# First mixture of experts with tokens sorted by expert through DRAM

## The chip, the cores and the metric

The kernel runs on one core of one Trainium2 chip. The metric is the device time of one launch in microseconds. The core has five engines with queues of their own: TensorE (PE in the rows, its weight loads PEld), VectorE (DVE), ScalarE (ACT), GpSimd (POOL) and SyncE (SP, which only issues DMAs here). They meet through semaphores alone.

## The reference

The input `x` has 8 batches of 256 tokens with 128 features, 2,048 tokens in all. Two layers follow, each an attention over a context and a mixture of experts; each adds to `x`. The part that changes is the first mixture of experts:

```python
x = x + L0_xattn(layernorm(x), ctx, ctx, ...)     # relative scores, 16 heads of 8
x = x + L0_ffn(layernorm(x), Wr, W1, W2, W3)
x = x + L1_xattn(layernorm(x), ctx, ctx, ...)
x = x + L1_ffn(layernorm(x), ...)                 # 16 experts, 2 chosen, one shared

def L0_ffn(x, Wr, W1, W2, W3):                    # 8 experts, 2 chosen, hidden 192
    gate_logits = xf @ Wr
    w, idx = top_k(gate_logits, 2)
    w = softmax(w)
    comb = sum(w * one_hot(idx, 8))               # (token, expert)
    h = einsum('nc,ech->neh', xf, W1)
    g = einsum('nc,ech->neh', xf, W3)
    y = einsum('neh,ehc->nec', silu(h) * g, W2)
    return einsum('nec,ne->nc', y, comb)
```

All of it is float32. Six of eight terms of the last sum are zero for each token.

## The kernel before

The activations `X` stay in SBUF as 16 tiles of 128 tokens. Four stages follow one another, each a block of five instruction streams: `relative_attention` (from line 76), `experts` for the first layer (from line 1314), `attention` (line 711) and `experts` for the second layer. The order in each engine's stream is written out by hand. A stage's streams are Python generators: `next(ahead["vector"])` in one stage issues the next piece of the following stage at that place, so that the next stage's opening runs in the shadow of the one before.

**First attention.** For each of 8 batches and each of 4 groups of 4 heads (`g`), ScalarE copies products with the relative table to `qe`; SyncE writes them to a DRAM tensor `rel` (`rows_out`, line 187) and reads them back skewed (`rows_in`, line 197) into `tr`. `rel` has two halves, taken by even and odd batches; behind each row stand 128 columns of mask values (`mask_rows`, line 168). VectorE's `scores` (L342) adds `tr` and finds row maxima, GpSimd's `less_max` (L271) subtracts them, TensorE transposes (L600), ScalarE takes exponentials (L470), TensorE weighs the values (L616) and turns the result (L625), VectorE's `output` (L354 to L361) adds it to `X`. SyncE issues the loads of the experts' weights during batch 5 (`next(ahead["sync"])`, line 237; L1450 to L1454). The opening of the experts (statistics, router, weights of the first 512 tokens) stands in batches 6 and 7.

**First experts.** Four chunks of 512 tokens. Each chunk goes through all 8 experts: their 8 x 192 hidden columns are 12 blocks of 128. For each of the 48 (chunk, block) pairs TensorE computes gate and up products in float32r, each as three passes over split operands (L1822), scaled inputs first having been made by a spread of the token's weight (L1817), VectorE (L1624), ScalarE (L1740) and GpSimd (L1495). ScalarE takes a tanh (L1721), VectorE multiplies twice (L1631, L1637), and TensorE adds the block to the output in plain fp32 (L1857):

```python
def product(to, which, i, x, signal):
    for n, (wp, xp) in enumerate(((0, 0), (1, 0), (0, 1))):
        ins = nc.tensor.matmul(to, parts[:, which, wp, i, :], x[:, xp, :], start=(n == 0), stop=(n == 2))
...
    nc.tensor.matmul(acc[:], Wd[:, i, :], hid[:, n % (LAG + 1), :], start=(i == 0), stop=(i == blocks - 1))
```

In the last chunk the opening of the second attention (loads L792 to L798, its first projections L1125, GpSimd's memsets L850 to L856) is issued ahead between blocks.

**Second attention.** `statistics` (L875) and `normalize` (L888) of batch b + 2 stand inside batch b; GpSimd's stream has the inverse deviation (L829) and the biases (L838, L843). The second experts repeat the form of the first with 16 experts of 64.

## Time and profile before

| | |
|---|---|
| median of 3 runs | 675.64 us (675.3 to 680.23) |
| the profiled execution | 679.29 us, of which its span 677.4 us |
| busy in the span | PE 597.3 us (88%), DVE 489.7 (72%), ACT 391.7 (58%), POOL 260.2 (38%) |
| mean granted TensorE clock | 0.972 |
| HBM read, written | 34.70 MB, 30.41 MB |
| DMA packets on SyncE's queue | 88,576, 72.91 MB |

The shares are means over stages that differ, so they do not say what bounds one of them. The page's slices of the span show two kinds: in the first third the DMA engines are nine tenths busy or more, later hardly at all; TensorE is nine tenths busy in nearly all slices of the last two thirds. The chain that ended last lies wholly within the second experts in this profile (574 to 674 us), so the earlier stages have to be read from the windows, the groups by line and the timeline.

### The profile page before, as it was taken

How to read it: one execution, taken by the hardware profiler on the slowest of the kernel's cores; microseconds unless marked ns; L12 is line 12 of the kernel's file. 1: busy time of each engine (PE TensorE's matmuls, PEld its weight loads, DVE VectorE, ACT ScalarE, POOL GpSimd, SP SyncE). 2: the span in 40 equal slices, each digit the busy share in tenths (PEclk: the TensorE clock that was granted, in tenths of full speed). 3: DMA queues.
4: the chain of work that ended last, by engine and by line, in shares of the span. 5: the costliest groups of instructions: out<-in, count | busy, mean ns of one | idle time of the engine just before them, and what ended most of it. 6: DMA issues, size and time to landing. Idle time of an engine off the chain costs nothing. (4 is left out here: it accounts for less than half of the span.)

```text
span 677.4 us, 11653 instructions
## 1 busy us (share of the span) xinstructions
PE 597.3 (88%) x3488; PEld 392.8 (58%) x3488; DVE 489.7 (72%) x1473; ACT 391.7 (58%) x788; POOL 260.2 (38%) x221
## 2 busy tenths in 40 slices
PE   2788798888888788999999979999999997999997
PEld 1356566656656554555555646666666654667764
DVE  5376666776786768687876767788778864788764
ACT  1667576776766443334334557778877763554552
POOL 6144454644656465232333430100012040554543
PEclk9789899999999979999999999999999998999999
DMA  9899989889899030000000101111041100000000
GB/s 268 233 338 309 307 258 297 274 270 299 279 330 295 27 106 1 0 1 0 1 1 0 23 17 40 40 41 31 11 118 32 33 1 8 29 0 17 17 6 25
DMA packets 89788, 74.25 MB, mean 110 GB/s; under 512 B 5456, under 2 KB 86224, under 8 KB 89728
## 3 DMA queue, kind: packets, MB, share of 16 engines
q1 hardware_dynamic: 88576, 72.91, 35.8%
q8 instruction: 30, 0.49, 0.3%
q0 software_dynamic: 144, 0.52, 0.2%
q14 instruction: 30, 0.25, 0.1%
q10 hardware_dynamic: 1008, 0.08, 0.1%
HBM read 34.70 MB, written 30.41 MB: 96 GB/s over the span
## 5 line engine op out<-in xcount | busy, mean ns | idle before, releaser
L271 POOL TENSOR_TENSOR a_Tm<-a_T,a_rowmax 128x512 f32<-128x512 f32 x64 | 94.3, 1473 | 95.1 <-DVE a_rowmax L342 94.8
L1822 PE MATMUL bank<-m_s_xparts,m_s_parts 128*128 128x512 f32 x360 | 123.9, 470 | 1.3 <-PEq L1307 0.9
L916 DVE TENSOR_REDUCE a_nmax<-bank 128x2 f32<-128x512 f32 x128 | 87.5, 696 | 16.6 <-PE bank L1141 15.3
L1038 ACT ACTIVATE a_PT<-bank 128x512 f32<-128x512 f32 x128 | 73.5, 611 | 35.8 <-PE bank L1158 35.5
L1721 ACT ACTIVATE m_s_tanh<-bank 128x512 f32<-128x512 f32 x84 | 50.3, 598 | 73.1 <-PE bank L1822 71.7
L1631 DVE SCALAR_TENSOR_TENSOR m_s_gated<-m_s_tanh,bank 128x512 f32<-128x512 f32 x84 | 57.4, 683 | 45.0 <-ACT m_s_tanh L1721 44.9
L1822 PEld LDWEIGHTS bank<-m_s_xparts,m_s_parts 128*128 128x128 f32 x360 | 68.1, 195 | 37.4 <-issue 26.0
L1857 PE MATMUL bank<-m_s_hid,m_s_Wd 128*128 128x512 f32 x168 | 88.0, 609 | 0.2 <-POOL m_s_hid L1504 0.2
L342 DVE CUSTOM_DVE_ANT_0 a_T<-bank,a_tr 128x128 f32<-128x128 f32 (+1 forms) x256 | 75.5, 352 | 11.3 <-PE bank L591 9.5
L462 ACT COPY a_qe<-bank 128x512 f32<-128x512 f32 x96 | 55.1, 595 | 36.5 <-PE bank L580 29.3
L1495 POOL TENSOR_TENSOR m_s_xsparts<-m_s_xs,m_s_xsparts 128x512 fp32r<-128x512 f32 x32 | 41.0, 1282 | 75.4 <-ACT m_s_xsparts L1740 75.4
L1158 PE MATMUL bank<-a_qm,a_kmask 128*128 128x256 f32 x256 | 62.6, 327 | 1.7 <-DVE a_qm L925 1.1
L470 ACT ACTIVATE a_PT<-bank 128x512 f32<-128x512 f32 x96 | 54.5, 606 | 11.5 <-PE bank L600 10.6
L1504 POOL TENSOR_TENSOR m_s_hid<-m_s_scaled,m_s_bcS 128x512 f32<-128x512 f32 x32 | 41.2, 1293 | 49.7 <-DVE m_s_scaled L1642 43.1
L600 PE MATMUL bank<-identity,a_Tm 128*128 128x128 f32 x384 | 53.7, 276 | 7.2 <-ACT a_PT L470 5.6
L1158 PEld LDWEIGHTS bank<-a_qm,a_kmask 128*128 128x128 f32 x256 | 42.0, 190 | 26.8 <-issue 17.2
L1141 PE MATMUL bank<-a_kmask,a_qst 128*128 128x512 f32 x128 | 54.0, 423 | 3.1 <-DVE a_nmax L916 2.1
L600 PEld LDWEIGHTS bank<-identity,a_Tm 128*128 128x128 f32 x384 | 44.5, 141 | 17.1 <-POOL a_Tm L271 7.0
L580 PE MATMUL bank<-a_ErM,a_qst 128*128 128x512 f32 x96 | 42.9, 469 | 9.3 <-DVE a_kst L325 4.6
L591 PE MATMUL bank<-a_kmask,a_qst 128*128 128x512 f32 x96 | 39.2, 463 | 7.2 <-DVE a_rowmax L342 7.1
L325 DVE SCALAR_TENSOR_TENSOR a_qst<-bank,a_bqR,a_high 128x256 fp32r<-128x256 f32 x32 | 14.0, 479 | 42.9 <-ACT a_high L437 42.9
L1175 PE MATMUL bank<-a_PT,a_vaug 128*32 128x256 f32 x512 | 41.5, 402 | 1.4 <-ACT a_PT L1038 1.4
(158 smaller groups left out, 1120.4 us busy)
## 6 DMA issues: line engine op xcount, KB each, us to landing
relative_scores<-a_qe SPq DMA_DIRECT2D x32, 512.0 KB, 5.1
a_tr<-relative_scores SPq DMA_DIRECT2D x32, 512.0 KB, 5.8
relative_scores<-a_qe SPq DMA_DIRECT2D x32, 256.0 KB, 4.8
a_tr<-relative_scores SPq DMA_DIRECT2D x32, 256.0 KB, 4.0
a_kmask<-a_kst SPq DMA_DIRECT2D x64, 128.0 KB, 3.8
relative_scores<-a_mask SPq DMA_DIRECT2D x8, 512.0 KB, 6.6
a_ctxT<-in_ctxT_dram SPq DMA_DIRECT2D x16, 128.0 KB, 4.0
out_dram<-X SPq DMA_DIRECT2D x4, 256.0 KB, 2.3
```

Of the source, the lines that this page charges most:

```text
L271: nc.gpsimd.tensor_tensor(Tm[:, g % 2, :, c], T[:, g % 2, :, c], rowmax[:, g % 2, t, :].unsqueeze(2).to_broadcast([P, HH, P * (t + 1)]), A ...
L342: ins = nc.vector.tensor_tensor_reduce(out=T[:, g % 2, hh, c], in0=src[:, k * n:k * n + n], in1=tr[:, g, hh, c], scale=1.0, scalar=LOWEST, ...
L462: nc.scalar.copy(to, src).then_inc(ring_read, 1)
L470: nc.scalar.activation(to, ttb[(g + f) % 2][:].rearrange("p (h i) -> p h i", i=P), ACT.Exp, scale=SCALE).then_inc(pt_ready, 1)
L600: ins = nc.tensor.transpose(ttb[(g + f) % 2][:, hh * P:hh * P + P], Tm[:, g % 2, hh, f * P:f * P + P], ident[:])
L916: nc.vector.tensor_reduce(nmax[:, g % 2, f // 2, c:c + QUAD + 1:QUAD], score_bank(u, f)[:].rearrange("p (h j) -> p h j", j=S), AX.X, ALU.m ...
L1038: nc.scalar.activation(PT[:, g % 2, f].rearrange("p j i -> p (j i)"), stb[f % 2][:], ACT.Exp, scale=SCALE).then_inc(pt_ready, 1)
L1141: nc.tensor.matmul(score_bank(G * b + g, f)[:], qst[:, p, g, t * P:t * P + P], kmask[p][:, 2 * k:2 * k + 2, g, :], start=True, stop=True). ...
L1158: ins = nc.tensor.matmul(stb[f % 2][:, jt * S:jt * S + S], kmask[p][:, f, g, jt * P:jt * P + P], qm[:, g % 2, :], start=True, stop=True)
L1631: nc.vector.scalar_tensor_tensor(gated[:, n % 2, :], tanh[:, n % 2, :], 1.0, gate_bank[n % 2][:], ALU.add, ALU.mult).then_inc(gated_ready, 1)
L1822: ins = nc.tensor.matmul(to, parts[:, which, wp, i, :], x[:, xp, :], start=(n == 0), stop=(n == 2))
L1857: nc.tensor.matmul(acc[:], Wd[:, i, :], hid[:, n % (LAG + 1), :], start=(i == 0), stop=(i == blocks - 1)).then_inc(hid_used, 1)
```

## The change

The dense first experts are replaced by a new function `routed_experts`. Each half of 1,024 tokens (two chunks of 512) is routed as a whole: each token has two slots, sorted by expert, each expert's slots padded to whole tiles of 128; 23 tiles hold any division. Ranks come from products with a triangular matrix and a matrix of ones. GpSimd scatters the normalized rows to their slots in DRAM by indirect DMAs, 128 rows of 512 bytes each. SyncE loads two tiles a step; TensorE turns them, multiplies by gate and up weights of the tile's expert in one plain fp32 product of 384 columns (the expert's offset read from a register), turns the 192 hidden columns in two halves, multiplies by the down weights (two plain products of 128 columns); SyncE stores the results to a second DRAM tensor. GpSimd gathers each token's two rows by indirect DMAs, and VectorE adds them to `X` with their weights. The slots lie in the half of the relative scores that even batches use, so `rel` becomes two tensors with tiles of 128 rows outermost. The routing of the first half is issued inside batches 3 to 7 of the first attention, its 16 scatters inside batch 7; the second half's routing and scatters stand in the first steps of the experts. Batches 0 to 3 are gathered and summed in the experts' last steps, batches 4 to 7 inside the second attention. The load of the gate and up weights moves from batch 5 to the end of SyncE's stream of the first attention.

```diff
-                    sp.dma_start(
-                        rel[p, HH * g:HH * g + HH, :, S:PITCH].rearrange("h (t i) l -> i (h t) l", i=P),
-                        mask[:].unsqueeze(1).to_broadcast([P, HH * IT, P])).then_inc(mask_rows_out[p], 16)
+                    for t in range(IT):
+                        sp.dma_start(
+                            rel[p][t, HH * g:HH * g + HH, :, S:PITCH].rearrange("h i l -> i h l"),
+                            mask[:].unsqueeze(1).to_broadcast([P, HH, P])).then_inc(mask_rows_out[p], 16)
...
-                        rel[p, HH * g:HH * g + HH, P * t:P * t + P, l0:S].rearrange("h i l -> i h l"),
+                        rel[p][IT - 1 - t, HH * g:HH * g + HH, :, l0:S].rearrange("h i l -> i h l"),
...
             scores_ahead(0, 0)
+            next(ahead["sync"])
...
-                if b == B - 3:
-                    next(ahead["sync"])
+            next(ahead["sync"])
...
+            SHARED = ((0, 3), (3, 0), (5, 0), (7, 0), (7, 1), (7, 2), (7, 3))
...
-                    if g == 1 and b >= B - 2:
+                    if (b, g) in SHARED:
...
+            SHARED = {(3, 0): 1, (4, 0): 1, (4, 2): 1, (5, 0): 1, (6, 0): 1, (6, 2): 1,
+                      (7, 0): 1, (7, 1): 2, (7, 3): 1}
+            FINAL = {(3, 0): 2, (5, 0): 4, (7, 1): 6}
...
+            LENT = {(4, 10): 1, (4, 14): 2, (6, 10): 3, (6, 14): 4, (7, 14): 5}
...
+            def lend(b, n):
+
+                if (b, n) in LENT:
+                    pe.wait_ge(ring_read, FILLS * b + n - 1)
+                    next(ahead["tensor"])
...
+    E, HID, HALF = 8, 192, 96
+    TILES = (2 * P * PART + (P - 1) * E) // P
+    STEPS = [(h, j, min(2, TILES - j)) for h in range(PARTS) for j in range(0, TILES, 2)]
...
+    def gather(pool, b):
+        h = b // 4
+        if b % 4 == 0:
+            for r in range(2):
+                steps = [s for s in range(N) if STEPS[s][0] <= h and s % 2 == r]
+                pool.wait_ge(y_out[r], 16 * len(steps))
+            pool.wait_ge(gather_ready, h + 1)
+        after(pool, x_new, b - 1)
+        for t in range(IT):
+            k = IT * (b % 4) + t
+            for j in range(2):
+                nc.gpsimd.indirect_dma_start(
+                    fetched(b)[:, t, j, :], None, slots_out[0:TILES * P * (h + 1), :],
+                    bass.IndirectOffsetOnAxis(index[h][:, j, k:k + 1].bitcast(U32), 0)).then_inc(y_in[b % 2], 16)
+    def combine(dve, b):
+        h = b // 4
+        dve.wait_ge(y_in[b % 2], 16 * 2 * IT * (b // 2 + 1))
+        for j in range(2):
+            for t in range(IT):
+                k = IT * (b % 4) + t
+                ins = nc.vector.scalar_tensor_tensor(tokens(X, b, t), fetched(b)[:, t, j, :], weight[h][:, j, k:k + 1],
+                                                     tokens(X, b, t), ALU.mult, ALU.add)
+            if j == 0:
+                ins.then_inc(added, 1)
+                dve.wait_ge(added, b + 1)
+        ins.then_inc(x_new, 1)
...
+        def load(s):
+            h, j, n = STEPS[s]
+            if j == 0:
+                sp.wait_ge(scattered, 16 * 2 * PART * (h + 1))
+            after(sp, turned_full, s - LOADS + 1)
+            sp.dma_start(xt[:, s % LOADS, 0:n, :], slots_of(TILES * h + j, n)).then_inc(x_in[s % LOADS], 16)
+        def store(s):
+            h, j, n = STEPS[s]
+            sp.wait_ge(ys_ready, s + 1)
+            r = P * (TILES * h + j)
+            sp.dma_start(slots_out[r:r + P * n, :].rearrange("(n p) d -> p n d", p=P),
+                         ys[:, s % 2, 0:n, :]).then_inc(y_out[s % 2], 16)
+        for s in range(LOADS):
+            load(s)
+        for s in range(N):
+            if s >= 1 and s + LOADS - 1 < N:
+                load(s + LOADS - 1)
+            if s >= 3:
+                store(s - 3)
+            if s in ahead_at["sync"]:
+                next(ahead["sync"])
+        for s in range(N - 3, N):
+            store(s)
...
+        def scatter(h, ks):
+            if h:
+                pool.wait_ge(scattered, 16 * 2 * PART * h)
+            else:
+                for g in range(G):
+                    pool.wait_ge(*programs["relative_read"][g])
+            pool.wait_ge(index_ready, h + 1)
+            for k in ks:
+                for j in range(2):
+                    nc.gpsimd.indirect_dma_start(
+                        slots, bass.IndirectOffsetOnAxis(target[h][:, j, k:k + 1].bitcast(U32), 0),
+                        xn[:, PART * h + k, :], None).then_inc(scattered, 16)
+        yield
+        inverse_deviation(0)
+        yield
+        inverse_deviation(1)
+        yield
+        scatter(0, range(0, 2))
+        yield
+        inverse_deviation(2)
+        for k in range(2, PART, 2):
+            scatter(0, range(k, k + 2))
+            yield
+        inverse_deviation(3)
+        scatter(1, range(PART))
+        gather(pool, 0)
+        gather(pool, 1)
+        next(ahead["gpsimd"])
+        next(ahead["gpsimd"])
+        next(ahead["gpsimd"])
+        gather(pool, 2)
+        gather(pool, 3)
...
+        def hidden(s):
+            for i in range(STEPS[s][2]):
+                n = first[s] + i
+                g = products[n % 3]
+                dve.wait_ge(tanh_ready, n + 1)
+                after(dve, hid_ready, n - 1)
+                nc.vector.scalar_tensor_tensor(gated[:, n % 2, :], tanh[:, n % 4, :], 1.0, g[:, 0:HID],
+                                               ALU.add, ALU.mult).then_inc(gated_ready, 1)
+                dve.wait_ge(gated_ready, n + 1)
+                after(dve, hT_full, s - 1)
+                nc.vector.tensor_tensor(hid[:, s % 2, i, :], gated[:, n % 2, :], g[:, HID:2 * HID], ALU.mult
+                                        ).then_inc(hid_ready, 1)
...
+        for s in range(N):
+            hidden(s)
+            if s == 2:
+                choose(3)
+            if s == 3:
+                shares(3)
+            if s == 4:
+                places(1)
+                owners(1)
+            if s in COMBINE:
+                combine(dve, COMBINE.index(s))
+            if s in ahead_at["vector"]:
+                next(ahead["vector"])
...
+        def up(s):
+            h, j, _ = STEPS[s]
+            pe.wait_ge(xT_ready, s + 1)
+            for i in range(STEPS[s][2]):
+                n = first[s] + i
+                after(pe, hid_ready, n - 2)
+                nc.tensor.matmul(products[n % 3][:, 0:ROW], xT[:, s % 3, i * P:i * P + P],
+                                 W[:, bass.ds(owned[h][j + i], ROW)], start=True, stop=True).then_inc(up_full, 1)
...
+                for j in range(2):
+                    c = (2 * i + j) * P
+                    ins = nc.tensor.matmul(y[:, i * P:i * P + P], hidT[:, s % 2, c:c + P],
+                                           Wd[:, bass.ds(owned[h][first_tile + i] + j * D, D)],
+                                           start=(j == 0), stop=(j == 1))
...
+        for s in range(N):
+            if s == N // PARTS:
+                load_owners(1)
+            up(s)
+            if s + 2 < N:
+                turn(s + 2)
+            if s == 1:
+                turn_input(3)
+            if s == 2:
+                logits(3)
+            if s == 4:
+                ranks(1)
+            if s >= 1:
+                turn_hidden(s - 1)
+            if s >= 2:
+                down(s - 2)
...
+        routed["gather"](pool, 4)
+        routed["gather"](pool, 5)
...
+            if b in (2, 3):
+                routed["gather"](pool, b + 4)
...
+            if b >= 4:
+                routed["combine"](dve, b)
+            dve.wait_ge(routed["x_new"], b + 1)
...
-    rel = nc.dram_tensor("relative_scores", [2, H, S, PITCH], F32).ap()
+    rel = [nc.dram_tensor(f"relative_scores{p}", [IT, H, P, PITCH], F32).ap() for p in range(2)]
...
+        steps = dict(combine=(15, 17, 20, 22), sync=(8, 23), vector=range(15, 23), scalar=range(17, 24),
+                     tensor=range(17, 24))
```

## Rows read from the trace of the kernel before

**Rows 1.** Windows by stage: busy us (count) per engine, clock, DMA share, GB/s.
```profile
0.00:220.00 220.00, 174.44 (x1219) 121.26 (x1220) 148.01 (x649) 142.44 (x281) 112.34 (x91) 0.96 0.94 289
220.00:236.00 16.00, 12.05 (x126) 8.45 (x126) 12.38 (x66) 7.47 (x14) 7.75 (x6) 1.00 0.08 29
236.00:393.70 157.70, 146.47 (x524) 84.49 (x525) 117.51 (x261) 65.37 (x127) 62.06 (x53) 0.96 0.06 16
393.70:574.20 180.50, 165.92 (x1236) 110.95 (x1236) 139.04 (x310) 128.48 (x283) 30.15 (x35) 0.99 0.13 33
574.20:677.40 103.20, 98.40 (x384) 67.62 (x384) 72.72 (x187) 47.89 (x84) 47.93 (x38) 0.98 0.06 17
```

**Rows 2.** Groups by line, 236 to 393.7 us: count | busy, mean ns.
```profile
L1822 PE MATMUL bank<-m_s_xparts,m_s_parts 128*128 128x512 f32 x144 | 56.2, 500 | 0.4 <-POOL m_s_parts L1484 0.3
L1857 PE MATMUL bank<-m_s_hid,m_s_Wd 128*128 128x512 f32 x96 | 51.5, 620 | 0.0
...
L1631 DVE SCALAR_TENSOR_TENSOR m_s_gated<-m_s_tanh,bank 128x512 f32<-128x512 f32 x48 | 32.8, 683 | 26.1 <-ACT m_s_tanh L1721 26.1
...
L1721 ACT ACTIVATE m_s_tanh<-bank 128x512 f32<-128x512 f32 x48 | 28.7, 598 | 41.4 <-PE bank L1822 40.9
...
L1477 POOL TENSOR_TENSOR m_s_rstd<-m_s_veps,m_s_half 128x4 f32<-128x4 f32 x3 | 3.0, 1007 | 12.2 <-DVE m_s_veps L1555 12.2
...
L1696 ACT COPY m_s_xnT<-bank 128x512 f32<-128x512 f32 x3 | 1.7, 579 | 0.0
...
L1011 ACT COPY a_xnT<-bank 128x256 f32<-128x256 f32 x2 | 0.7, 374 | 2.3 <-PE bank L1113 2.3
```

**Rows 3.** Chain that ended last: start us, us, what.
```profile
588.31 0.86 PE bank L1857 x2
589.17 1.40 PE bank L1822 x6
...
606.79 0.44 PE bank L1791 x4
```

**Rows 4.** Waits, 236 to 393.7 us: total us, times, longest.
```profile
PEld bank L1822 <- issue: 13.7, 57, 0.3
```

**Rows 5.** Windows, the first attention near its end.
```profile
180.00:200.00 20.00, 17.98 (x142) 12.53 (x143) 13.84 (x67) 14.87 (x30) 10.42 (x10) 1.00 1.02 325
```

**Rows 6.** Timeline of VectorE: start us, us, instruction, [idle before].
```profile
214.90 0.08 DVE L342 DVE_READ_ACCUMULATOR2_ANT a_rowmax<- 128x1 f32 x1
...
220.54 0.29 DVE L342 CUSTOM_DVE_ANT_0 a_T<-bank,a_tr 128x128 f32<-128x128 f32 x1 [1.83 <-DMA a_tr<-relative_scores]
...
231.47 0.19 DVE L1600 TENSOR_TENSOR m_s_cw<-m_s_lg,m_s_top 128x32 f32<-128x32 f32 x1
231.69 0.19 DVE L1601 TENSOR_TENSOR m_s_cw<-m_s_cw,m_s_th 128x32 f32<-128x32 f32 x1
...
235.30 0.42 DVE L361 TENSOR_TENSOR X<-X,a_att 128x256 f32<-128x256 f32 x1
```

**Rows 7.** Timeline of GpSimd, last batch of the first attention.
```profile
213.70 1.04 POOL L271 TENSOR_TENSOR a_Tm<-a_T,a_rowmax 128x512 f32<-128x512 f32 x1 [1.58 <-DVE a_rowmax L342]
...
227.41 1.90 POOL L271 TENSOR_TENSOR a_Tm<-a_T,a_rowmax 128x1024 f32<-128x1024 f32 x1 [0.27 <-DVE a_rowmax L342]
```

**Rows 8.** Groups by line, second attention, VectorE.
```profile
L925 DVE TENSOR_TENSOR a_qm<-bank,a_qst 128x256 fp32r<-128x256 f32 x32 | 13.6, 425 | 17.6 <-PE bank L1148 17.6
```

**Rows 9.** Timeline of SyncE, 185 to 238 us.
```profile
192.80 0.43 SPq L1454 DMA_DIRECT2D m_s_Wu<-in_m_Wu_dram  x1
```

**Rows 10.** DMA issues: count, KB each, median us to landing.
```profile
a_ctxT<-in_ctxT_dram SPq DMA_DIRECT2D x16, 128.0 KB, 4.0
...
a_WoT<-in_WoT_dram SPq DMA_DIRECT2D x1, 64.0 KB, 2.5
```

**Rows 11.** Windows, start of the first experts.
```profile
236.00:256.00 20.00, 16.77 (x52) 10.63 (x53) 13.27 (x26) 8.69 (x17) 11.13 (x10) 0.74 0.30 93
```

**Rows 12.** Timeline of GpSimd, first 24 us.
```profile
1.31 0.75 POOL L243 DMA_DIRECT2D a_qe<-in_ErR_dram  x1 [0.32 <-issue]
```

More of the change, by code:

```diff
@@ L152, in bank_of @@
             return ring[fill % 2]
+        ahead["relative_read"] = [(tr_in[g], 16 * IT * (B - 1)) for g in range(G)]
         block = ctx.enter_context(nc.Block())
@@ L380, in _, with routing @@
             normalize(1, 1)
+            SHARED = {(3, 0): 1, (4, 0): 1, (4, 2): 1, (5, 0): 1, (6, 0): 1, (6, 2): 1,
+                      (7, 0): 1, (7, 1): 2, (7, 3): 1}
+            FINAL = {(3, 0): 2, (5, 0): 4, (7, 1): 6}
+            def routing(b, g):
+                if (b, g) in FINAL:
+                    dve.wait_ge(x_new, FINAL[b, g])
+                for _ in range(SHARED.get((b, g), 0)):
+                    next(ahead["vector"])
             for b in range(B):
@@ L390, in _ @@
                     stack(b + 1, 1 - p, 3)
+                routing(b, 0)
                 scores(b, p, 1)
@@ L393, in _ @@
                     statistics(b + 2, p)
-                elif more:
-                    dve.wait_ge(x_new, 2)
-                    next(ahead["vector"])
+                routing(b, 1)
                 scores(b, p, 2)
+                if begun:
+                    output(b - 1, 1 - p)
                 if further:
                     normalize(b + 2, p)
-                if begun:
-                    output(b - 1, 1 - p)
+                routing(b, 2)
                 scores(b, p, 3)
-                if more and not further:
-                    next(ahead["vector"])
-            next(ahead["vector"])
-            next(ahead["vector"])
+                routing(b, 3)
             output(B - 1, 1)
@@ L508, in _ @@
                 exps(b, 0, third)
+                if b in (3, 5):
+                    next(ahead["scalar"])
                 if more:
-                    relative(b + 1, 1, range(3))
+                    relative(b + 1, 1, two)
+                    if b in (3, 5):
+                        next(ahead["scalar"])
+                    relative(b + 1, 1, third)
                 if begun:
@@ L515, in _ @@
                 exps(b, 1, two)
+                if b in (4, 6):
+                    next(ahead["scalar"])
                 if more:
@@ L519, in _ @@
                 if more:
+                    if b in (3, 5, 6):
+                        next(ahead["scalar"])
                     relative(b + 1, 3, two)
@@ L530, in _ @@
                     chunk(b + 2, 1)
+            next(ahead["scalar"])
+            next(ahead["scalar"])
             oT(B - 1, 0)
@@ L716, in sb, with attention @@
+def attention(nc, ctx, X, ident, bank, d, ahead, routed):
     def sb(name, shape, dt=F32, during=ctx):
```

432 lines of the change are left out of this document (410 added, 22 removed).

## The prediction

> **What bounds the kernel now.** I read the table of stages first [rows 1]. It cuts the profiled execution into the first attention (to 236 us), the first experts (157.7 us), the second attention (180.5 us) and the second experts (103.2 us). The span is 677.4 us, 679.29 us with what lies around it; that is 3.65 us over the median of the runs shown, 675.64.
>
> In the first experts TensorE is busy 146.5 of 157.7 us, VectorE 117.5, and DMA all but idle [rows 1]. The groups by line [rows 2] say why: 48 blocks of 128 hidden columns, each over 512 tokens, for all eight experts. The chain [rows 3] gives clean prices at full clock: six float32r passes 1.40 us, two passes of a plain fp32 product of 512 columns 0.86 us (so 1.68 ns a column), four transposes 0.44 us. The 48 blocks need about 48 x (1.40 + 0.86) = 108 us of it. The waits [rows 4] add short gaps of 0.24 us before weight loads (13.7 us in 57). So the stage is bound by TensorE's work.
>
> The first attention is bound by DMA: its share is 1.02 in 180 to 200 us [rows 5], and VectorE's scores of the last batch wait 1.83 us for the relative rows [rows 6]. Only its last 16 us have idle DMA engines [rows 1]; there the order is VectorE's scores, GpSimd's subtraction, transposes, products. GpSimd's subtractions end at 229.3 us (227.41 + 1.90) [rows 7], the stage at 235.7 (235.30 + 0.42) [rows 6], so 6.4 us of other work follow the last of them.
>
> **The change, part by part.** Tokens are sorted into tiles of 128 per expert. Each half of 1,024 tokens has a fixed 23 tiles, 46 in all, worked in 24 steps of two.
>
> TensorE's work. A tile costs one product of 384 columns (384 x 1.68 = 0.645 us), two of 128 (0.43) and three transposes (0.33), from [rows 3]: 1.41 us, x 46 = 64.6 us. Weights are addressed by a register, which no row shows. From below it costs nothing, as issue runs beside the array; from above a 0.24 us gap like those of [rows 4] at each of three products, 33 us. I take 0.1 us a tile, 4.6 us, near the low end, since those gaps stand at weight loads that wait, not at addresses. Together 69.2 us.
>
> Other engines per tile. ScalarE: a tanh of 192 columns (0.33 by the 598 ns of 512 in [rows 2]) and its shares of three copies (0.37/2 + 0.58/2 + 0.37/2 by the copies of 256 and 512 columns there): 0.99 us. VectorE: two passes of 192 columns; 683 ns for 512 [rows 2] and 425 for 256 [rows 8] make 0.36 each, 0.75 with the gap. Both fit under 1.5 us a tile, so TensorE stays the bound inside the pipeline.
>
> Start. A load of slots (0.43 us to issue [rows 9], 4.0 to land as a 128 KB load in [rows 10]), two transposes, a copy and the first product give 6 us. The granted clock averages 0.74 of the 2.4 GHz level in the stage's first 20 us today [rows 11], so much of them ran at 1.2 GHz; I add 2 us for that.
>
> Routing of the second half lies inside the pipeline. VectorE's chained small operations start 0.22 us apart [rows 6]: choosing is some 3.2 us, places and owners (some 23 of them) 5.3. VectorE's slack of two steps (3.0 - 1.5 us in each) swallows about 2.9 us of each lump; I charge 3 us in all.
>
> Scatters and gathers. GpSimd issues 64 indirect DMAs of 128 rows of 512 bytes, 32 each way; no row shows one. Call the time that one holds GpSimd c. The nearest from below is its own plain DMA of 128 rows, 0.75 us [rows 12]. From above, if GpSimd were held until landing, 2.5 us as the 64 KB load WoT [rows 10]. I take c = 1.2, nearer the row of the same queue, with something for reading the list of row numbers.
>
> The Trainium skill's page "DMA: Bandwidth & Descriptors", section "Anatomy of one DMA — SWDGE (gpsimd) path", gives each such DMA a fixed 2.0 us plus its bytes, 2.15 us for 64 KB by my estimate; if that all fell on GpSimd, the sum below would give 674 us. It also says that most of it is the write's receipt, and the 0.75 us for which the plain one holds GpSimd agrees [rows 12].
>
> *Second half's scatter.* Its row numbers are ready at about 8 + 3 + 4 x 3.0 + 4.5 = 27.5 us of the stage (steps of 3.0 us). Sixteen DMAs at 1.2 us, 2 us to land, then the load (4.4): 53 us. TensorE wants those slots for the transposes in step 10, at 8 + 3 + 30 + 1.4 = 42.4. Stall: 10 us. SyncE's stores queue behind that load, and ScalarE behind the stores, so nothing slips past it.
>
> *Reading 23 owners* into TensorE's registers before step 12: 2 us, bounds 0 and 6.
>
> *Gathers.* From step 12 on, step s starts at 8 + 3 + 10 + 2 + 3s = 23 + 3s. The first gather needs step 11's store, issued in step 14 (65 us) and landed 3 us later, then four DMAs and 2 us: 74.8. VectorE comes to it after step 15's hidden values, at 70.5, waits 4.3, sums and takes statistics (2.1): 6.4 us, 3.5 after 2.9 us of slack. The third is queued on GpSimd behind two inverse deviations and the second attention's memsets (5.6 us) and lands at 95.2 where VectorE wants it at 89.0; with what follows, 8.1 less the slack, 5.2 us. Together 8.7.
>
> *End.* The second attention's opening on TensorE (some ten products of 256 columns, two of 128, four transposes: 5.3 us) and the last step's drain, 1.5.
>
> Stage: 6 + 2 + 69.2 + 3 + 10 + 2 + 8.7 + 5.3 + 1.5 = 107.7 us against 157.7: **50.0 us less**.
>
> First attention. The 1.5 MB of expert weights are now issued after the last batch instead of before it [rows 9]; at 325 GB/s [rows 5] that is 4.8 us of the bound resource, of which I credit 3. Eight more issues of mask rows carry the same bytes and hide behind them (8 x 0.43 = 3.4 us if not). Routing of the first half (some 11 us of VectorE over batches 3 to 6) lies in 72 us of idle VectorE [rows 1]; if that cover failed, it would show whole. In the last batch the cover is gone. GpSimd does four subtractions of 3 us (1.04 + 1.90) [rows 7] and between them scatters. VectorE's scores of the first group end at 215.0 (214.90 + 0.08) [rows 6], 212.0 with the credit; places (3.4 us) hold the first scatter until 215.4. Then come 4c, 3.0, an inverse deviation of 2.2 (its power 1.01 [rows 2], the other three operations less), 4c, 3.0, 4c, 3.0: the last subtraction ends at 240.9 and the stage 6.6 later, at 247.5 instead of 235.9: **11.6 us more**, credit included.
>
> Second attention. Four batches take their sums there: 4 x 1.2 us on VectorE, which is busy 139 of 180 us where TensorE is busy 166 [rows 1], and eight gathers on a GpSimd that is mostly idle: **3 us more**, between 0 and 8. Second experts: nothing changes.
>
> **Sum.** 679.29 - 50.0 + 11.6 + 3 = 643.9 for an execution like the profiled one; less the 3.65 us, **640 us**. One microsecond of c is worth 12 (the scatters ahead of the last subtraction) + 16 + 4 + 4 = 36 us. So c = 0.75 gives 624 and c = 1.7 gives 658.
>
> **Rivals.** *Slower: GpSimd's descriptors set the end.* Place: the last batch, the second scatter, the gathers. At c = 2.5 the sum is 640 + 1.3 x 36 = 687 us; it decides from c = 2.35. For it: a scatter has a list to read and two addresses a row. Against: the plain DMA of as many rows takes 0.75 us [rows 12]. Chance 0.09.
>
> *No gain.* Either GpSimd is held through most of the transfer, c = 2.1, a little under the landing of [rows 10]: 640 + 0.9 x 36 = 672 us. Or every register-addressed product drains the queue, 33 instead of 4.6 us: 668. Nothing in the rows excludes either; both need a price far from the nearest row. I give 660 to 682 us a chance of 0.13, most of it the first.
>
> The first of these is what the fixed cost in the Trainium skill (the page and section named above) would do if the issuer bore it; what the section says of the receipt speaks against that.
>
> *Faster than forecast.* Scatters at 0.75 us and addresses free: 624 - 4.6, and the routing lumps hidden too (-3), the credit whole (-2): 614. For it: everything stalled here is stalled on c. Below 620: chance 0.16.
>
> *Forecast*, 620 to 660: chance 0.62.
>
> **How the numbers follow.** About 1% (669 and 682 us) is what a measurement of this kernel can tell from no change. Faster has 0.16 + 0.62 and half of the no-gain case, 0.84; the same 0.06; slower 0.10. The range of 8 in 10 runs from 606 to 672: it takes the forecast, most of the faster case and half of no gain.
>
> **What would show it.** In the changed profile: indirect DMAs on GpSimd near 1.2 us each; the product of 384 columns near 0.65 us and steps of 2.8 to 3.0 us; one gap of TensorE of some 10 us about 45 us into the experts, ended by a DMA; VectorE waiting for gathers; the first attention ending near 247 us with GpSimd's subtraction as the last releaser; the experts' stage near 108 us. Wrong it would be if c is over 2 us, if TensorE shows issue gaps at every register-addressed product, or if the first attention, not only its last batch, grows.

## The result and the profile after

The changed kernel takes 660.86 us (median of 4 runs, 658.59 to 663.53) against 676.43 of the kernel before in the same session: a ratio of 0.9733, 95% interval 0.9698 to 0.9767. It is faster by 15.6 us where 35.6 were forecast (675.64 to 640). The profiled execution took 663.53 us, its span 661.7. The windows of the changed kernel by stage, with the columns of [rows 1], the first attention cut at 247, where it was forecast to end:

```profile
0.00:247.00 247.00, 187.74 (x1290) 130.75 (x1291) 151.86 (x753) 149.64 (x299) 126.64 (x115) 0.94 0.85 261
247.00:263.30 16.30, 11.53 (x85) 8.19 (x83) 3.77 (x24) 6.00 (x13) 9.51 (x9) 0.60 0.10 33
263.30:374.90 111.60, 82.56 (x464) 63.84 (x464) 50.05 (x182) 53.57 (x150) 40.39 (x43) 0.87 0.35 95
374.90:558.50 183.60, 170.10 (x1236) 112.72 (x1236) 143.18 (x326) 129.25 (x283) 45.89 (x51) 0.97 0.15 39
558.50:661.70 103.20, 98.39 (x384) 67.58 (x384) 72.79 (x188) 47.84 (x84) 47.85 (x38) 0.98 0.06 17
```

The experts' stage takes 111.6 us, the second attention 3.1 more than before, both close to the forecast. The first attention ends at 263.3. GpSimd's timeline in its last batch, which answers to [rows 7]:

```profile
221.15 1.04 POOL L275 TENSOR_TENSOR a_Tm<-a_T,a_rowmax 128x512 f32<-128x512 f32 x1 [0.81 <-PE bank L631]
222.51 1.89 POOL L275 TENSOR_TENSOR a_Tm<-a_T,a_rowmax 128x1024 f32<-128x1024 f32 x1 [0.33 <-DVE a_rowmax L348]
227.15 1.13 POOL L964 DMA_INDIRECT relative_scores<-m_s_xn,m_s_target  x1 [2.74 <-DVE m_s_target L1055]
228.58 0.97 POOL L964 DMA_INDIRECT relative_scores<-m_s_xn,m_s_target  x1 [0.30 <-DVE a_rowmax L348]
...
250.39 2.89 POOL L275 TENSOR_TENSOR a_Tm<-a_T,a_rowmax 128x512 f32<-128x512 f32 x2
...
257.26 0.96 POOL L964 DMA_INDIRECT relative_scores<-m_s_xn,m_s_target  x1 [0.30 <-issue]
```

The first subtraction starts at 221.15 instead of 213.70, so 7.4 us are lost before the scatters come in. From 227.15 GpSimd has no gap over 0.61 us until 258.2. The last subtraction ends at 253.28, and the last addition of the attention ends 10.0 us later. In the experts (TensorE's timeline), one steady step, and the stall ahead of the second half:

```profile
299.99 1.46 PE L1267 MATMUL bank<-m_s_W,m_s_xT 128*128 x4
301.28 0.38 PE L1249 MATMUL bank<-identity,m_s_xt 128*128 128x128 f32 x2
301.50 0.60 PE L1277 MATMUL bank<-identity,m_s_hid 128*96 128x128 f32 x4
301.93 1.06 PE L1289 MATMUL bank<-m_s_Wd,m_s_hidT 96*128 x8
302.83 1.46 PE L1267 MATMUL bank<-m_s_W,m_s_xT 128*128 x4
...
316.08 0.69 PE L1249 MATMUL bank<-identity,m_s_xt 128*128 128x128 f32 x2 [9.07 <-DMA m_s_xt<-relative_scores]
```

A step, from one product of gate and up weights (L1267) to the next, is 2.84 us (299.99 to 302.83), the stall 9.07. Where the 19.7 us of the span's error lie:

| part | before | forecast | after | error |
|---|---|---|---|---|
| start of the last batch's first subtraction | 213.70 | 210.7 | 221.15 | +10.4 |
| from there to the end of the last subtraction | 15.6 | 30.2 | 32.1 | +1.9 |
| from there to the end of the attention | 6.4 | 6.6 | 10.0 | +3.4 |
| first experts | 157.7 | 107.7 | 111.6 | +3.9 |
| the rest | 283.7 | 286.7 | 286.8 | +0.1 |

### The profile page after: what moved, and what is told of

It is laid out like the page before. It is cut to its first block and busy times, and to the rows that moved or that the text cites. A ratio compares the mean times of both kernels' runs of the same rounds, so it can differ in the third digit from the quotient of the medians.

```text
span 661.7 us, 11825 instructions
## 1 busy us (share of the span) xinstructions
PE 550.3 (83%) x3456; PEld 383.1 (58%) x3456; DVE 421.7 (64%) x1472; ACT 386.3 (58%) x828; POOL 270.3 (41%) x254
## 5 line engine op out<-in xcount | busy, mean ns | idle before, releaser
L631 PE MATMUL bank<-identity,a_Tm 128*128 128x128 f32 x384 | 57.1, 286 | 14.2 <-POOL a_Tm L275 10.5
L2463 PE MATMUL bank<-m_s_xparts,m_s_parts 128*128 128x512 f32 x216 | 67.7, 449 | 1.0 <-PEq L1948 0.9
L631 PEld LDWEIGHTS bank<-identity,a_Tm 128*128 128x128 f32 x384 | 47.0, 147 | 24.9 <-POOL a_Tm L275 16.1
L1782 PE MATMUL bank<-a_kmask,a_qst 128*128 128x512 f32 x128 | 55.4, 434 | 1.7 <-PEq L1337 1.1
L2463 PEld LDWEIGHTS bank<-m_s_xparts,m_s_parts 128*128 128x128 f32 x216 | 40.9, 194 | 19.4 <-issue 12.3
L622 PE MATMUL bank<-a_kmask,a_qst 128*128 128x512 f32 x96 | 40.8, 480 | 12.1 <-DVE a_rowmax L348 12.0
L881 POOL DMA_INDIRECT m_s_xn<-m_slots_out,m_s_index x32 | 31.9, 996 | 27.2 <-issue 27.0
L1267 PE MATMUL bank<-m_s_W,m_s_xT 128*128 x92 | 37.4, 524 | 6.7 <-DVE m_s_hid L1084 5.8
L964 POOL DMA_INDIRECT relative_scores<-m_s_xn,m_s_target x32 | 31.2, 974 | 28.2 <-DVE m_s_target L1053 16.3
L2362 ACT ACTIVATE m_s_tanh<-bank 128x512 f32<-128x512 f32 x36 | 21.5, 598 | 31.7 <-PE bank L2463 30.8
```

Source lines behind the costliest of these rows:

```text
L631: ins = nc.tensor.transpose(ttb[(g + f) % 2][:, hh * P:hh * P + P], Tm[:, g % 2, hh, f * P:f * P + P], ident[:])
L1782: nc.tensor.matmul(score_bank(G * b + g, f)[:], qst[:, p, g, t * P:t * P + P], kmask[p][:, 2 * k:2 * k + 2, g, :], start=True, stop=True). ...
```

## Experiments: what the batches lose

The mark in this section is that first subtraction: 213.70 before, 221.15 after. Each mark is read from one profile. Three other kernels that leave everything ahead of the mark as it is in the changed one (the scatters behind, the constant addresses and the second half routed earlier, all below) have it at 220.22 to 220.90, so a difference of 1 us or less does not count. The kernel before took 677.2 to 677.7 us (medians) beside these runs.

**Layout alone**, in the kernel before:

```diff
-rel = nc.dram_tensor("relative_scores", [2, H, S, PITCH], F32).ap()
+rel = [nc.dram_tensor(f"relative_scores{p}", [IT, H, P, PITCH], F32).ap() for p in range(2)]
```

> The kernel before with one part of the change alone: the relative scores lie in two tensors, one per parity, each cut by row tile first, so that the mask rows take 16 transfers instead of 8. No routing is moved. Theory A (the first attention grew because the routing of the first half of the tokens now stands between its batches; the layout is free): the time stays at 676 us (674 to 679), and GpSimd's first subtraction of the last batch starts at 213 to 215 us, as before (213.70). Theory B (the growth before the last batch comes from the layout and the eight more mask transfers): 683 to 687 us, and that subtraction starts at 220 to 222 us, as in the changed kernel (221.15).

677.16 us, ratio 1.0001 (0.9979 to 1.0023), mark at 213.35. Theory B is out; the eight more mask issues are hidden, as forecast.

**All routing of the first half behind the last batch:**

```diff
-            SHARED = {(3, 0): 1, (4, 0): 1, (4, 2): 1, (5, 0): 1, ...}
-            LENT = {(4, 10): 1, (4, 14): 2, (6, 10): 3, (6, 14): 4, (7, 14): 5}
+            SHARED = {}
+            LENT = {}
...
             output(B - 1, 1)
+            dve.wait_ge(x_new, 8)
+            for _ in range(10):
+                next(ahead["vector"])
```

> The changed kernel with all routing of the first half of the tokens (statistics, normalization, logits, choice, ranks, places, owners, on all four engines, and the five lent banks of TensorE) done after the last batch instead of in batches 3 to 7, and the 16 scatters behind it. Theory A (routing between the batches): without it the first subtraction of the last batch starts at 210.7 to 214 us (before: 213.70, less up to 3 for the weights that are loaded later), and the last subtraction starts about 22 us after it, as before. Theories B and C: it stays at 219 to 222 us. The time itself is longer in every theory, since the routing (some 25 us in series) and 16 scatters of 1.27 us now lie bare: 680 to 700 us.

Mark at 208.35 (680.76 us in all, one run), so routing between the batches costs 221.15 - 208.35 = 12.8 us. This is the loss; its carrier was still open. (Theory C in the text above is the order of two steps of VectorE, tried next.) The error of the forecast is 2.4 us smaller, 10.4: it was reckoned from the kernel before, whose batches 6 and 7 hold the opening of its own experts, and this run has no such work ahead of the mark. That this makes up the 2.4 us was not tried.

**One line that the forecast did not price.** The change also puts VectorE's `output(b - 1)` ahead of `normalize(b + 2)` (the diff of the change above does not show it). It was put back in the changed kernel, and tried alone in the one before:

```diff
-                if begun:
-                    output(b - 1, 1 - p)
                 if further:
                     normalize(b + 2, p)
+                if begun:
+                    output(b - 1, 1 - p)
```

> The changed kernel with VectorE's order of two steps put back: the normalization of the batch after next again ahead of the output of the batch before. Theory A (routing between the batches): no difference, 659 to 663 us, first subtraction of the last batch at 220 to 222 us. Theory C (the later normalization starts the projections of each batch later, and that is the growth): 651 to 657 us, that subtraction at 212 to 217 us.

> The kernel before with one line of the change alone: VectorE's output of the batch before now ahead of the normalization of the batch after next. Theory O (this order is worth time by itself, since putting it back in the changed kernel cost 6.0 us): the first subtraction of the last batch starts at 208 to 211.5 us instead of 213.70, and the time is 671 to 674 us. Rival (it matters only where routing stands in the batches): 213 to 214.5 us, and 675 to 678 us.

Put back: 666.87 us (0.9841, 0.9803 to 0.9878), mark at 227.51. Theory C had the sign wrong: the new order is worth 6 us in the changed kernel. Alone in the kernel before: 676.62 us (0.9979, 0.9956 to 1.0001), mark at 212.91, no difference that shows. The order gains only where routing stands in the batches, as the rival had it.

**Weights loaded where they were before:**

```diff
                 scores_ahead(b + 1, 1 - p)
+                if b == B - 3:
+                    next(ahead["sync"])
-            next(ahead["sync"])
```

> The changed kernel with the 1.5 MB of expert weights loaded where the kernel before loaded its own, behind batch 5 of SyncE's program, instead of after the last batch. Theory A1 (the bandwidth that these weights took is worth 3 us, as forecast): the first subtraction of the last batch starts at 223 to 226 us and the time is 663 to 666 us. Theory A2 (the batches are by now bound by something else than the transfers, so the relief is worth nothing): 220 to 222 us, and 659 to 662 us.

Mark at 223.35, 2.2 us later (3 were credited), but 659.38 us (0.9726, 0.9686 to 0.9766): the relief is there in the attention (theory A1) and does not show in the time (theory A2).

**The routing products earlier on TensorE.** ScalarE's waits from 116.6 us to 222 (total, times, longest) pointed at the copies of logits and ranks, behind which its copies for the row transfers stand:

```profile
ACT a_qe L476 <- PE bank L611: 13.7, 21, 1.8
...
ACT m_s_lg L1137 <- PE bank L1227: 4.9, 2, 2.5
...
ACT m_s_rank L1145 <- PE bank L1239: 2.5, 1, 2.5
```

```diff
+                if more:
+                    lend(b + 1, 14)
                 if begun:
                     output(b - 1)
                 scores(b, p, 3, two)
                 weighted(b, p, 0)
                 if more:
-                    lend(b + 1, 14)
                     relative(*n, 3, two)
```

> The changed kernel with one step of TensorE moved: the routing products of logits and ranks (the second lent bank of a batch) are issued ahead of the output transposes, the scores of the fourth group and the weighted sums, instead of behind them. Theory S (ScalarE carries the loss: its copies of logits and ranks wait 7.4 us in batches 3 to 6 for those products, and the copies of relative scores, which feed the row transfers, stand behind them in its program): the first subtraction of the last batch starts at 214 to 217 us instead of 221.15, and the time is 653 to 657 us. Rival V (the loss is VectorE's own routing work between its scores, or the turns of the lent banks themselves): 220 to 222 us, and 659 to 662 us.

657.86 us (0.9715, 0.9668 to 0.9763), mark at 220.61, no difference from the changed kernel. Theory S falls. The named waits are gone, and the same time is waited for the next products:

```profile
ACT a_qe L476 <- PE bank L611: 19.7, 23, 2.4
...
ACT m_s_rank L1146 <- PE bank L1240: 0.2, 1, 0.2
```

**ScalarE's normalization given to VectorE:**

```diff
+        def normalize(k):            # on VectorE, k < 2
+            ins = nc.vector.tensor_scalar(xn[:, T * k + t, :], X[...], rstd[:, t:t + 1], shift[:, t:t + 1], ALU.mult, ALU.add)
```

> The changed kernel with the normalization of the first two groups of tokens (four ScalarE activations, 1.63 us, in each of batches 3 and 5) done by VectorE, behind its scores of the second group of the batch. Theory S (ScalarE's added time in batches 3 and 5, which lose 3.1 and 4.3 us against a kernel without routing there, is what delays them): the first subtraction of the last batch starts at 216 to 218.5 us instead of 221.15, and the time is 656 to 658.5 us. Rival V (each engine of the loop delays it by what it is given, VectorE as well as ScalarE): 220 to 223 us, 659 to 663 us.

665.51 us (0.9811, 0.9773 to 0.9849), mark at 229.01, worse than either theory had it. VectorE's first pass, and GpSimd beside it:

```profile
126.41 1.98 DVE L1094 TENSOR_SCALAR m_s_xn<-X,m_s_rstd,m_s_shift 128x128 f32<-128x128 f32 x1
```

```profile
125.42 2.89 POOL L275 TENSOR_TENSOR a_Tm<-a_T,a_rowmax 128x512 f32<-128x512 f32 x2
```

It ends at 128.39 and GpSimd's two subtractions at 128.31. Time taken off ScalarE did not help, time put on VectorE hurt, and part of that is time held by GpSimd, as the last section shows.

**VectorE's pieces where it waits anyway:**

```diff
-            SHARED = {(3, 0): 1, (4, 0): 1, (4, 2): 1, (5, 0): 1, (6, 0): 1, (6, 2): 1, ...}
+            SHARED = {(2, 3): 1, (3, 3): 1, (4, 3): 2, (5, 3): 1, (6, 3): 1, ...}
```

> The changed kernel with VectorE's routing of the first half moved to the end of a batch: it then stands ahead of the query stacks of the batch after next, for which VectorE waits up to 3.7 us for ScalarE anyway. Theory G (routing costs by where it stands: batches 4 and 6, which hold VectorE's choice and shares, lose 2.2 us each, and the batches with statistics some more): the first subtraction of the last batch starts at 214 to 218 us instead of 221.15, and the time is 653 to 658 us. Rival S (only ScalarE's and TensorE's parts delay the batches): 220 to 222 us, 659 to 662 us.

656.44 us (0.9692, 0.9654 to 0.9731), mark at 217.21: theory G, by 3.9 us. The pieces now stand ahead of the waits for ScalarE that VectorE has in any case.

**Idle work, one engine at a time**, in the kernel whose batches hold no routing (mark at 208.35). These kernels were run once each, for the mark and not for the total.

```diff
+ ScalarE, batches 3 and 5:   4 x nc.scalar.activation(dose[...], ident[:], ACT.Identity); nc.scalar.copy(dose[...512])
+ VectorE, the six places:    7 or 5 x nc.vector.tensor_copy(dose[...32], ident[:, 0:32]), each waiting for the last
+ lent bank, the five places: 4 transposes or 8 small products of ident into ring[0]; ScalarE copies it; then relative()
```

> The kernel with no routing in its batches (first subtraction of the last batch at 208.35 us), and in batches 3 and 5, at the places of the routing, idle work on ScalarE alone: four activations of 128 columns and one copy of 512, 2.2 us by the rows of the changed kernel (1.63 and 0.58), 4.4 in both. Theory P (the batch is a closed loop of engines, and what stands in ScalarE's program is passed on): 211.5 to 213 us, the batches that hold it 1.5 to 2.3 us longer. Rival I (ScalarE's waits swallow it): 208 to 209.5 us.

> The same kernel without routing in its batches (208.35 us), and idle work on VectorE alone: chained copies of 32 elements at the six places of the changed kernel's statistics, choices and shares, 7 + 7 + 5 + 7 + 7 + 5 = 38 of them of some 0.21 us, 8.0 us in all. Theory P (passed on, as the 2.2 us longer batches 4 and 6 suggest, which hold 2.6 us of it): 214 to 217 us. Rival I (VectorE waits a third of its time, and swallows it, as the forecast had it): 208 to 210 us.

> The kernel without routing in its batches (208.35 us to the first subtraction of the last batch), and the five turns of the lent bank alone, with idle data: TensorE waits for the bank, fills it (four transposes, or eight small products), ScalarE copies it, and TensorE's next relative scores wait for that copy, at the places of the changed kernel. Of the 12.8 us, idle work on ScalarE explained 0.5 and on VectorE 3.7. Theory B (the turns of the bank, which five times put a round from TensorE to ScalarE and back between the relative scores, are the rest): 214 to 218 us, batches 3 and 5 longest. Rival C (the turns are swallowed, and the rest comes from the waits of the routing chain for its own data): 208 to 211 us.

> The three kinds of idle work together, at the same places, in the kernel without routing in its batches: ScalarE's 4.4 us, VectorE's 8.0 us and the five turns of the bank, with none of the routing's own waits from engine to engine. Theory B (work and turns account for all): 219 to 222 us, as in the changed kernel (221.15). Rival C (the routing's own chain of waits is needed for the loss): 211 to 216 us.

| idle work | mark | added |
|---|---|---|
| none | 208.35 | |
| ScalarE, 4.4 us | 208.86 | 0.5 |
| VectorE, 8.0 us | 212.09 | 3.7 |
| five turns of the bank | 218.32 | 10.0 |
| all three | 223.96 | 15.6 |
| the real routing | 221.15 | 12.8 |

ScalarE swallows its part (0.5 us is no difference that counts), VectorE passes on about half (between the theories P and I), and the turns of the bank are the largest part, 2.0 us each on average. The three add up (14.2, together 15.6) to more than the real routing costs, so its own dependences are not needed to explain the loss. By what the idle work overshoots, 2.8 us, was not looked into: idle turns wait for nothing but the bank, so 10.0 is the size of this part rather than its exact share. Two pieces of the routing were not tried alone: the two inverse deviations of GpSimd in batches 3 and 5, 1.95 us each (121.84 to 123.79 us the first). VectorE's waits for TensorE's scores from about 116.6 us to the mark say where a turn is paid: first the kernel without routing, then with the turns alone, then the changed kernel.

```profile
DVE a_T L350 <- PE bank L617: 5.8, 13, 2.3
```

```profile
DVE a_T L353 <- PE bank L632: 16.4, 15, 3.8
```

```profile
DVE a_T L348 <- PE bank L622: 14.4, 11, 4.0
```

It waits 10.6 us longer with the turns and 8.6 with the routing. The DMA engines, which bound this stage before, feel it: their share from 116.6 us to the mark is 0.93 without routing and 0.83 in the changed kernel. One turn in the changed kernel, on ScalarE, TensorE and VectorE:

```profile
127.23 0.58 ACT L1132 COPY m_s_xnT<-bank 128x512 f32<-128x512 f32 x1 [0.26 <-PE bank L1219]
```

```profile
127.96 0.47 PE L611 MATMUL bank<-a_ErM,a_qst 128*128 128x512 f32 x1 [0.77 <-ACT m_s_xnT L1132]
128.27 0.63 PE L622 MATMUL bank<-a_kmask,a_qst 128*128 128x512 f32 x2
```

```profile
128.84 0.29 DVE L348 CUSTOM_DVE_ANT_0 a_T<-bank,a_tr 128x128 f32<-128x128 f32 x1 [4.02 <-PE bank L622]
```

TensorE waits for ScalarE's copy of the lent bank before its next relative score, the scores of the batch stand behind that in its program, and VectorE is idle for 4.02 us. ScalarE's own routing work meets the turn here: its four normalizing passes (124.38 to 126.01 us) stand ahead of the copies that free the bank.

## Experiments: the last batch and the experts

**All 16 scatters behind the last subtraction:**

```diff
-            SHARED = ((0, 3), (3, 0), (5, 0), (7, 0), (7, 1), (7, 2), (7, 3))
+            SHARED = ((0, 3), (3, 0), (5, 0), (7, 1), (7, 3))      # scatter(0, range(PART)) in the last
```

> The changed kernel with all 16 scatters of the first half behind GpSimd's last subtraction of the last batch, instead of 12 of them between its subtractions. Theory T (the subtractions behind scatters set the end of the first attention): the last subtraction ends at 237 to 242 us instead of 253.3, the attention's last addition is at 246 to 251 us instead of 262.9; the 16 scatters of 1.27 us end at 258 to 262 us, about where they do now (258.2 for the last of them), so the experts' first transposes start at 266 to 269 us instead of 270.6, and the time is 656 to 659 us. Rival (the rest of the attention's tail, not the subtractions, sets its end): the last addition stays at 258 to 263 us and the time at 659 to 663 us.

The last addition moves to 251.1 us, 11.7 earlier, and the time is 661.39 us (0.9759, 0.9717 to 0.98). TensorE's wait for the first slots (waits, from 230 us) has all of it:

```profile
PE bank L1247 <- DMA m_s_xt<-relative_scores: 21.8, 1, 21.8
```

The last scatter now starts at 262.26 instead of 257.26, and the first transposes at 272.1 instead of 270.6. What the experts' stage waits for can be read from SyncE's first DMA in it, first in the changed kernel, then here:

```profile
263.58 0.65 SPq L906 DMA_DIRECT2D m_s_Wd<-in_m_Wd_dram  x1
```

```profile
265.48 0.65 SPq L906 DMA_DIRECT2D m_s_Wd<-in_m_Wd_dram  x1
```

In the changed kernel it comes 0.29 us behind the end of the last addition (263.29), 5.4 behind the end of the last scatter (258.22): the attention's end sets the start, as the forecast had it. In ten more runs of this document it comes 0.29 to 0.30 us behind that addition. Here it comes 2.3 us behind the end of the last scatter (263.22), 13.9 behind the last addition (251.55): the scatters set it. So theory T has the attention's end right and its gain wrong: 11.7 us off the attention push the scatters 5.0 us back, and the stage starts later.

**Constant addresses** in the register-addressed products (most tiles take another expert's weights):

```diff
-                                 W[:, bass.ds(owned[h][j + i], ROW)], ...
+                                 W[:, (j + i) * E // TILES * ROW:((j + i) * E // TILES + 1) * ROW], ...
```

> The changed kernel with constant addresses in all register-addressed products (tile j of 23 takes the weights of expert 8j/23, so most tiles are multiplied by another expert's weights); the owners are still loaded into the registers. Theory N (a register-addressed product costs nothing): steps stay at 2.84 us and the time is 659 to 662 us. Rival, as forecast (0.1 us a tile): 4.6 us less, 655 to 657 us. Rival with drained queues (33 us): 625 to 632 us.

660.49 us (0.974, 0.9697 to 0.9783), and a step still takes 2.84 us. A register-addressed product costs nothing here; the 0.1 us a tile of the forecast is 0.

**Second half routed earlier:**

```diff
+        choose(3)
         for s in range(N):
             hidden(s)
-            if s == 2:
-                choose(3)
-            if s == 3:
+            if s == 0:
                 shares(3)
-            if s == 4:
+            if s == 1:
                 places(1)
```

> The changed kernel with the routing of the second half taken forward inside the experts' stage: normalization, transposes and logits ahead of the first tile, choice ahead of step 0 instead of behind step 2, places and owners behind step 1 instead of step 4. Theory R (TensorE's stall before step 12, 9.1 us, is the late second scatter): the second scatter starts 6 to 9 us earlier (284 to 287 us instead of 292.6), the stall is 0 to 3 us, and the time 652 to 656 us. Rival (the load of step 12 is held by the stores or the descriptors, not by the row numbers): the stall stays at 8 to 10 us, and the time is 660 to 664 us, by the routing that now lies bare ahead of the first tile.

654.15 us (0.967, 0.9596 to 0.9743). The second scatter starts at 284.4 instead of 292.6, and the stall (TensorE's waits, from 290 us) shrinks from 9.1 to 3.1 us, close to theory R:

```profile
PE bank L1244 <- DMA m_s_xt<-relative_scores: 3.1, 1, 3.1
```

**Together.** The places already behind batch 6 and four scatters ahead of the last batch; then the two moves that gained alone; then those with the last batch's subtractions on VectorE:

```diff
+                if not more:
+                    less_max(b, g)      # VectorE: nc.vector.tensor_tensor(Tm, T, rowmax, ALU.subtract)
```

> Three moves together in the changed kernel: VectorE's routing of the first half at the ends of the batches with the places already behind batch 6, so that four scatters go ahead of the last batch and four behind its last subtraction; and the second half's routing taken forward as in the run before. Theory (GpSimd is busy without a break from the first scatter to the last, so an earlier start of the scatters is an earlier start of the experts): the last scatter of the first half ends at 246 to 251 us instead of 258.2, the experts' first transposes start at 258 to 264 us instead of 270.6, and the time is 640 to 648 us. Rival (the scatters ahead of the last batch only delay its subtractions, and the experts' opening is bound elsewhere): 650 to 655 us, as with the second half's routing taken forward alone (654.15).

> The changed kernel with two moves that each gained alone: VectorE's routing of the first half at the ends of the batches (4.4 us) and the second half's routing taken forward (6.7 us). If they are independent, as they lie in different stages: 648 to 652 us. If one takes the other's gain: 652 to 656 us.

> Those two moves, and in the last batch alone the subtractions of the row maxima done by VectorE instead of GpSimd, so that GpSimd has only its 16 scatters and one inverse deviation from the row numbers on. Theory D (GpSimd's 31 us without a break, of which 12 are subtractions, set the experts' start): the last scatter of the first half is at 244 to 248 us instead of 258.2, the experts' first transposes at 257 to 263 us instead of 270.6, and the time is 639 to 646 us. Rival (VectorE's four longer groups delay the last batch as much, or what follows the last subtraction sets the end): 647 to 653 us.

The first: 653.45 us (0.9642, 0.9605 to 0.9679). The scatters could start only at 221.5, when the ranks had come, and held the last batch's first subtraction until 226.5; the rival was right. The second: 651.0 us (0.9603, 0.9546 to 0.9659), so the two gains add. The third: 647.93 us (0.954, 0.9465 to 0.9614), the fastest kernel of the study and faster than the changed one; against the second its interval overlaps. Its time is in the rival's range. Its last scatter starts at 246.2, as theory D had it, but the attention ends at 254.58, which starts the experts' stage (SyncE's first DMA at 254.88), and the first transposes come at 264.8 and not by 263: TensorE waits 7.9 us there for the second half's normalized tokens, which now stand ahead of the first tile.

## Why the forecast missed

**The step that failed** is "Routing of the first half (some 11 us of VectorE over batches 3 to 6) lies in 72 us of idle VectorE". The 72 us are VectorE's idle time of the whole first attention. From 116.6 us, where the routing goes in, to the mark it is busy 72.8 of 97.1 us in the kernel before, so only 24.3 us of them lie there, and they are waits, most of all for ScalarE (VectorE's waits of the kernel before, 116.6 to 213.7 us):

```profile
DVE a_qst L325 <- ACT a_high L437: 14.1, 6, 3.7
DVE a_T L342 <- PE bank L591: 4.2, 14, 0.3
```

VectorE's pieces of the routing did not stand at those six waits for ScalarE; put ahead of them, they gave 3.9 us back. What the routing adds to TensorE's and ScalarE's programs, five turns of a bank out of the ring of two that feeds the relative scores, was not priced at all; by the idle turns it is the largest part (10.0 us), and it shows as the longer waits for TensorE's scores (14.4 us above). VectorE's own share came through by half (3.7 of 8.0 us). The forecast's own clause, that the routing "would show whole" if that cover failed, came near the size of the loss (11 for 12.8) by luck: it priced VectorE's work, which is the smaller part. The sign that the prediction named for being wrong, a first attention that grows outside its last batch too, is what the changed profile shows.

**The credit of 3 us** for the later weights: 2.2 in the attention, nothing that shows in the time.

**Indirect DMAs on GpSimd**, which answer to [rows 12] (groups by line: busy us, mean ns):

```profile
L881 POOL DMA_INDIRECT m_s_xn<-m_slots_out,m_s_index x32 | 31.9, 996 | 27.2 <-issue 27.0
L964 POOL DMA_INDIRECT relative_scores<-m_s_xn,m_s_target x32 | 31.2, 974 | 28.2 <-DVE m_s_target L1053 16.3 <-issue 8.6 <-DVE m_s_target L1055 2.7
```

With the 0.30 us between two of them, c is 1.27 us where 1.2 was taken: right, and both rivals on c are out. The Trainium skill's page "DMA: Bandwidth & Descriptors", section "Anatomy of one DMA — SWDGE (gpsimd) path", has the 2.0 us that were weighed; the trace does not show GpSimd bearing them.

**The last batch** came as forecast, 32.1 against 30.2 us. Its tail took 10.0 us instead of 6.6. The 6.6 were read from rows at full clock ([rows 1], 1.00 in 220 to 236 us); here TensorE had waited 9.8 us for GpSimd's subtractions from 228 to 254 us, and in the tail the granted clock was 0.50, the 1.2 GHz level:

```profile
253.30:263.30 10.00, 8.16 (x56) 6.33 (x56) 3.00 (x20) 1.97 (x4) 3.86 (x4) 0.50 0.08 26
```

The clock is not all of it: with all scatters behind the last subtraction the tail took 8.6 us (242.97 to 251.55) at a granted clock of 1.00. Products of the routing stand in the tail, which the 6.6 us did not hold: in the changed kernel eight of logits, 1.71 us.

**The experts** held: the stall (9.07 us for 10), the steps (2.84), the gathers (three waits of TensorE of 3.3, 1.2 and 2.2 us for 8.7). The register cost of 4.6 us was not there, as the run with constant addresses shows. That the stage still missed by only 3.9 us is a balance of errors and not all foresight. The clock took some of it back: the forecast charged a cold clock only at the start, but it fell behind the stall too (windows of the changed kernel, 316 to 326 us):

```profile
316.00:321.00 5.00, 4.92 (x22) 4.17 (x23) 0.04 (x1) 1.73 (x5) 0.00 (x0) 0.56 0.36 98
321.00:326.00 5.00, 4.17 (x28) 3.27 (x27) 1.99 (x6) 2.48 (x8) 0.00 (x0) 1.00 0.38 90
```

The error of this stage was not split further.

## What to carry to other kernels

An engine's idle time inside a loop of several engines is no cover by itself: first look at what it waits for, and price the new work on every engine and in every shared buffer of that loop. And count only the idle time that lies where the work goes. A turn of a small ring that two engines pass back and forth can cost a round trip even when it holds idle work; here 2.0 us on average, against 0.5 for all of ScalarE's added work. Where a stage's start waits for both the end of the stage before and a queue beside it, shortening the one at the price of the other shows nothing.

## What was not expected of the hardware

Some VectorE passes stop while GpSimd subtracts. In the changed kernel's places (VectorE's timeline), beside the subtraction of 222.51 to 224.40 us:

```profile
222.61 0.22 DVE L1040 TENSOR_REDUCE m_s_count<-m_s_grid 128x8 f32<-128x64 f32 x1
222.86 1.63 DVE L1041 TENSOR_TENSOR m_s_grid<-m_s_count,m_s_tables 128x64 f32<-128x64 f32 x1
224.52 0.22 DVE L1042 TENSOR_REDUCE m_s_begin<-m_s_grid 128x8 f32<-128x64 f32 x1
```

The product of two tiles takes 1.63 us and ends with the subtraction (224.49 and 224.40); the reduction of one tile ahead of it is untouched, and with GpSimd free (the last kernel above) the same product takes 0.22. In the run with the normalization on VectorE a pass that reads one tile was held as well (1.98 us); what sets it apart from the reduction, no run here shows. The Trainium skill's page "SBUF — State Buffer", section "SBUF: two separate sides", says that VectorE with two SBUF inputs and GpSimd share a pair of ports which one of them holds for a whole instruction; the rows here agree.
